# The last chunk of a down projection: high and low part of h stacked in 128 rows, two passes in place of three

**Profiler page.** One profiled execution on the slowest core, in us unless ns is written; L12 is line 12 of the kernel. 1 busy time (PEld: TensorE's weight loads), 2 busy tenths in 40 slices (PEclk: granted clock), 3 DMA queues, 4 the chain that ended last, 5 costly groups with the idle time before them and its releaser, 6 DMA issues.

```text
span 1944.9 us, 26655 instructions
## 1 busy us (share of the span) xinstructions
PE 1824.9 (94%) x10214; PEld 1023.1 (53%) x10214; DVE 887.3 (46%) x1342; ACT 430.2 (22%) x660; POOL 350.6 (18%) x261
## 2 busy tenths in 40 slices
PE   4898899888888969999999999999999999999998
PEld 2666644577767734444445444444545444444443
DVE  5688641668878864443443444344343311111111
ACT  3222110444444422222222222222222200000000
POOL 0222377212222211121111112111111000000000
PEclk9999999999999979999999999999999999999999
DMA  9242761479999953112111211212121321221220
GB/s 309 76 143 77 190 192 43 96 167 236 235 236 251 219 100 65 44 34 59 35 44 38 56 44 34 59 35 44 37 54 40 116 102 53 102 102 69 85 102 22
DMA packets 300527, 196.67 MB, mean 101 GB/s; under 512 B 260024, under 2 KB 274552, under 8 KB 298300
## 3 DMA queue, kind: packets, MB, share of 16 engines
q1 hardware_dynamic: 294236, 192.85, 39.2%
q10 hardware_dynamic: 6240, 3.15, 0.6%
HBM read 105.30 MB, written 50.80 MB: 80 GB/s over the span
## 4 chain that ended last, share of the span: by engine, by line
PE 51%; issue 32%; DVE 8%; POOL 4%; DMA 3%; ACT 1%; SPq 1%; POOLq 0%; DVEq 0%; ACTq 0%
PE psum L1276 49%; POOL arena L1016 2%; DMA arena<-in_x 2%; POOL small L942 1%; DVE arena L715 1%; PE psum L1485 1%; POOL arena L951 1%; DMA arena<-in_L_xattn_Wq 1%; DMA x_parts_scratch<-arena 1%; PE psum L1503 1%; PE psum L1269 1%; DVE arena L830 1%; DVE arena L495 1%; DVE small L684 0%; DVE small L410 0%
## 5 line engine op out<-in xcount | busy, mean ns | idle before, releaser
L1276 PE MATMUL psum<-arena 128*128 128x448 f16 (+9 forms) x9432 | 1753.0, 347 | 60.2 <-POOL arena L1016 15.7
L1276 PEld LDWEIGHTS psum<-arena 128*128 128x128 f16 (+5 forms) x9432 | 973.8, 106 | 820.5 <-issue 104.6
L1040 POOL TENSOR_TENSOR arena<-arena 128x1024 f16<-128x1024 f32 (+1 forms) x65 | 138.3, 2128 | 692.7 <-ACT arena L1218 692.7
L883 DVE SCALAR_TENSOR_TENSOR arena<-psum,small,arena 128x448 f32<-128x448 f32 x84 | 57.4, 684 | 409.0 <-PE psum L1276 409.0
L924 DVE SCALAR_TENSOR_TENSOR arena<-psum,small,arena 128x512 f32<-128x512 f32 x28 | 21.0, 750 | 333.1 <-PE psum L1276 320.9
L942 POOL TENSOR_TENSOR small<-small 112x1 f32<-112x1 f32 (+1 forms) x46 | 37.0, 804 | 588.5 <-DVE small L384 588.4
L1218 ACT ACTIVATE arena<-arena 128x1024 f16<-128x1024 f32 (+1 forms) x65 | 68.7, 1057 | 277.8 <-DVE arena L869 277.8
L1231 ACT ACTIVATE arena<-arena 128x448 f16<-128x448 f32 (+1 forms) x88 | 50.7, 576 | 291.9 <-DVE arena L883 291.9
L1016 POOL TENSOR_TENSOR arena<-arena 128x224 f16<-128x224 f32 x64 | 62.0, 969 | 144.4 <-ACT arena L1137 144.4
L889 DVE TENSOR_TENSOR arena<-arena 128x448 f16<-128x448 f32 (+1 forms) x88 | 55.0, 625 | 57.5 <-ACT arena L1231 57.5
L867 DVE TENSOR_TENSOR arena<-arena,psum 128x1024 f32<-128x1024 uint32 x65 | 79.4, 1221 | 2.6
(11 more groups left out here) (179 smaller groups left out, 750.0 us busy)
## 6 DMA issues: line engine op xcount, KB each, us to landing
h_scratch<-arena SPq DMA_DIRECT2D x88, 224.0 KB, 2.9
arena<-h_scratch SPq DMA_DIRECT2D x13, 1408.0 KB, 6.1
arena<-in_ctx SPq DMA_DIRECT2D x32, 512.0 KB, 4.5
arena<-in_x SPq DMA_DIRECT2D x32, 448.0 KB, 5.7
x_scratch<-arena SPq DMA_DIRECT2D x32, 448.0 KB, 3.5
arena<-in_L_ffn_down_qweight SPq DMA_DIRECT2D x21, 512.0 KB
x_parts_scratch<-arena SPq DMA_DIRECT2D x16, 448.0 KB, 5.5
arena<-in_ctx SPq DMA_DIRECT2D x16, 448.0 KB
```

What stands on the lines that cost most here:

```text
L883: dve.scalar_tensor_tensor(h_f[0:n, :], up[0:n, :], sc_u[0:n, :], g_act[0:n, :], ALU.mult, ALU.mult).then_inc(s_hf, 1)
L1040: pool.tensor_tensor(dst[1], src, dst[0], ALU.subtract).then_inc(s_wl, 1)
L1276: mm = pe.matmul(out, a, r, start=(k == 0), stop=(k == len(pairs) - 1))
```

**Old kernel.**

| | us |
|---|---|
| median of 3 runs | 1948.36 (1944.59 to 1948.92) |
| the profiled execution, its own time | 1946.6 |
| its span in the trace | 1944.9 |
| TensorE matmul busy | 1824.9 (94%) |
| VectorE busy | 887.3 (46%) |
| ScalarE busy | 430.2 (22%) |
| GpSimd busy | 350.6 (18%) |

**Task.**

```python
Wg = _dequant(gate_qweight, gate_scales, gate_qzeros, gate_g_idx)
Wu = _dequant(up_qweight, up_scales, up_qzeros, up_g_idx)
Wd = _dequant(down_qweight, down_scales, down_qzeros, down_g_idx)   # (2752, 1024)
h = jax.nn.silu(xf @ Wg) * (xf @ Wu)                                # (1792, 2752)
out = h @ Wd
# then: x = _layernorm(x + out)
```

**Modification.** In the last chunk the low part of h is stored not as a part of its own but in rows 64 to 127 of the high part's tile, under the 64 rows of the high part. The down weights of that chunk are made with rows 64 to 127 as a copy of rows 0 to 63 (the packed rows are loaded twice, and the selection of scales is doubled); their low part is zero in rows 64 to 127, written by a memset on GpSimd. The product then takes two passes over this chunk: high weights by the stacked tile, low weights by the stacked tile. Loads of a tile of h leave out the part that is no longer used.

```diff
# VectorE, selection of scales
-                step(dve.memset(sel_w[:, FF:FP].bitcast(U32), 0))
...
                 step(dve.tensor_scalar(sel_w[:, 0:FF], idx_w, row21, None, ALU.is_equal))
+                step(dve.tensor_scalar(sel_w[:, FF:FP], idx_w[:, FF - LASTC:FF], row21, None, ALU.is_equal))
# VectorE, unpacking
-                    dve.wait_ge(s_qd, 16 * (e + 1))
+                    dve.wait_ge(s_qd, 16 * (NI + 1) if is_last(e) else 16 * (e + 1))
# GpSimd
+            def low_part_of_last(q):
+                pool.wait_ge(s_wl, q)
+                pool.memset(wd[LASTC:P, NI - 1, 1, :], 0.0).then_inc(s_z, 1)
+                pool.wait_ge(s_z, 1)
+                pool.wait_ge(s_wh, q + 1)
+                pool.tensor_tensor(wd[0:LASTC, NI - 1, 1, :], wbuf[2][0:LASTC, :], wd[0:LASTC, NI - 1, 0, :],
+                                   ALU.subtract).then_inc(s_wl, 1)
...
-                low_part(down_no(i), wd_parts(i), 2)
+                if is_last(i):
+                    low_part_of_last(down_no(i))
+                else:
+                    low_part(down_no(i), wd_parts(i), 2)
# TensorE
-                    product(bk[2 * s + c], [(ht[s][:, i, a, :], wd[:, i, w, c * HALF:(c + 1) * HALF])
-                                            for i in range(NI) for w, a in PASSES]).then_inc(s_d, 1)
+                    cols = slice(c * HALF, (c + 1) * HALF)
+                    product(bk[2 * s + c], [(ht[s][:, i, a, :], wd[:, i, w, cols])
+                                            for i in range(NI - 1) for w, a in PASSES]
+                            + [(ht[s][:, NI - 1, 0, :], wd[:, NI - 1, w, cols]) for w in range(2)]).then_inc(s_d, 1)
# SyncE (DMA)
-                sp.dma_start(wbuf[2].bitcast(I32)[0:w, :], rows8.unsqueeze(1).to_broadcast([w // 8, 8, D])).then_inc(s_qd, 16)
+                for at in range(0, P, w):
+                    sp.dma_start(wbuf[2].bitcast(I32)[at:at + w, :], rows8.unsqueeze(1).to_broadcast([w // 8, 8, D])
+                                 ).then_inc(s_qd, 16)
...
+                        if is_last(i):
+                            of, to = of[0:LASTC], h_d[half, l * LASTC:(l + 1) * LASTC, NI - 1, 0, :].rearrange("t p c -> p t c")
+                        sp.dma_start(to, of).then_inc(s_ho[u], 16)
...
-                        sp.dma_start(ht[0][:, NI - 1], h_d[0, :, NI - 1]).then_inc(s_h0, 16)
+                        sp.dma_start(ht[0][:, NI - 1, 0], h_d[0, :, NI - 1, 0]).then_inc(s_h0, 16)
...
-                sp.dma_start(ht[s].rearrange("p i l c -> p (i l c)"),
-                             h_d[bass.ds(tile, 1)].rearrange("o p i l c -> p (o i l c)")).then_inc(s_ht[s], 16)
+                most = (2 * NI - 1) * P
+                sp.dma_start(ht[s].rearrange("p i l c -> p (i l c)")[:, 0:most],
+                             h_d[bass.ds(tile, 1)].rearrange("o p i l c -> p (o i l c)")[:, 0:most]).then_inc(s_ht[s], 16)
```

More of the change, by code:

```diff
@@ L305, in decoder_layer @@
         s_ga = sem("gather_in_psum"); s_wf = sem("weights_f32_ready"); s_dq = sem("dequant_step")
-        s_wh = sem("weights_hi_ready"); s_wl = sem("weights_lo_ready")
+        s_z = sem("no_low_part"); s_wh = sem("weights_hi_ready"); s_wl = sem("weights_lo_ready")
         s_uo = sem("last_up_copied"); s_gp = sem("gate_in_psum"); s_up = sem("up_in_psum")
@@ L1804, in chunk @@
                     for l in range(2):
-                        sp.dma_start(h_d[half, :, bass.ds(i, 1), l, :].rearrange("t p o c -> p t (o c)"),
-                                     h_st[:, l, u * NT // 2:(u + 1) * NT // 2].rearrange("p (t c) -> p t c", c=P)
-                                     ).then_inc(s_ho[u], 16)
+                        of = h_st[:, l, u * NT // 2:(u + 1) * NT // 2].rearrange("p (t c) -> p t c", c=P)
+                        to = h_d[half, :, bass.ds(i, 1), l, :].rearrange("t p o c -> p t (o c)")
+                        if is_last(i):
+                            of, to = of[0:LASTC], h_d[half, l * LASTC:(l + 1) * LASTC, NI - 1, 0, :].rearrange("t p c -> p t c")
+                        sp.dma_start(to, of).then_inc(s_ho[u], 16)
                     if u == 0 and isinstance(i, int) and i == NI - 1:
                         sp.wait_ge(s_ho[0], 32 * (NI + 1))
-                        sp.dma_start(ht[0][:, NI - 1], h_d[0, :, NI - 1]).then_inc(s_h0, 16)
+                        sp.dma_start(ht[0][:, NI - 1, 0], h_d[0, :, NI - 1, 0]).then_inc(s_h0, 16)
             store_x2(NB - 1, (NB - 1) % 2)
```

**Effect.** The edit hardly moved the run time (-0.24%).

| us | before | after |
|---|---|---|
| median | 1947.29 (1940.3 to 1952.59, 20 runs) | 1942.67 (1938.95 to 1945.13, 20 runs) |
| the profiled execution, its own time | 1946.6 | 1943.58 |
| its span in the trace | 1944.9 | 1941.9 |
| matmuls | 10214 | 10186 |
| mean granted clock over the span | 0.989 | 0.984 |

The ratio after to before is 0.9976, with a 95% interval from 0.9968 to 0.9985: 4.7 us faster, between 2.9 and 6.2. The lower mean clock after comes from stages ahead of the change: from 735 to 1930 us the granted clock is 1.00 in both traces.

The account below looks back on a forecast made before the run. The prediction took TensorE to bound the kernel where the change acts, in the down projection. It summed 1948.36 - 6.05 + 0.2 = 1942.5 us and said 1942.2 us, with 1938.8 to 1944.8 for 8 in 10.

Parts of the forecast that it names:

- A pass of 64 useful rows costs a whole one: Down projection, last chunk: matmuls with zero lower rows cost a full 0.216 us; removing 28 saves 6.05 us.
- Nothing in the down projection gives time back: Down projection: nothing waits on VectorE or loads, so nothing is given back there; the 7 us tail stays.
- the clock stays: Down projection: TensorE's granted clock, 1.00 in the kernel before, was taken as unchanged in the sum.
- The rival that was named: Down projection: clock falling from 1.00 to 0.98 adds 8 us, about 1950 us; slower had chance 0.03.
- The head of the stage moves by 0 to 1 us: Head of the down projection: second packed-weight load starts about 8 us before unpacking, memset fits GpSimd's idle time; 0 to 1 us.
- A second claim about the head: Head of the down projection: storing 64 rows instead of 128 and loading half back can only come earlier.
- 0.2 us for the head: Term added in the sum, 0.2 us, where the head of the down projection was put at 0 to 1 us.
- The forecast of 1942.2 us: Whole kernel: the sum of 1942.5 us, set a little lower because earlier times reached from 1944.59 to 1948.92.
- the base: Whole kernel before the change: 1948.36 us, the starting time from which the sum was made.
- The case forecast as the likeliest: Whole kernel: faster by over 0.2%, chance 0.83; within 0.2% had 0.14, slower 0.03.

**Why the prediction held, and which step missed.**

The main cause of the measured outcome is the removed pass: 28 matmuls that TensorE no longer runs in a stage that it alone bounds. With the pass taken out alone, the time from the issue of the last chunk's down weights to the last matmul fell from 415.30 to 409.26 us; the change as made brought it to 410.89 us, and the kernel from 1947.29 to 1942.67 us. Between the two numbers lies a wait of TensorE that the change itself made: the doubled load of packed weights holds up a small load that TensorE needs.

- **A pass of 64 useful rows costs a whole one, 28 x 0.216 = 6.05 us.** Right: 6.04 us in that run, and 1820 matmuls take 392.98 us where 1848 took 399.02 (1937.74 - 1538.72), 0.2159 us each in both. The Trainium skill, "TensorE: Matmul & The Clock Gate", section "Back-to-back issue gap", gives N / 2.4 + 2.5 ns for an isolated matmul at full clock, 215.8 ns for 512 columns; the 215.9 ns of this trace agree, though they are of a stream and not of an isolated matmul. The same section of the Trainium skill states about 131 ns for sustained streams of 512 columns; this stream of 1820 matmuls, with its weight loads beside them, took 215.9 ns each, and the measurement decides here.
- **Nothing in the down projection gives time back, and the clock stays.** Right: the granted clock is 1.00 over the stage before and after, full speed (2.4 GHz), and the tail is 7.16 us in both. The rival that was named, a lower clock since the lower 64 rows now multiply real weights, did not occur: the stage took 392.98 us with zeros there (the pass taken out alone) and 392.98 us with real weights (the changed kernel with the selection issued first).
- **The head of the stage moves by 0 to 1 us, since the second load of packed weights comes well ahead of its unpacking.** This step missed. It asked when the weights themselves are needed and not what is issued behind them on the same queue. Behind them came the small load with the selection of scales, which TensorE's last gather needs, and which in the kernel before landed by 1528.07 us for a gather at 1528.24. Doubling the load of weights ahead of it, as a second transfer of 64 rows, moved its issue 0.7 us back and its landing 1.9 us further, and TensorE, which in this stage has no spare time, waited 2.42 us. A gap of 0.69 us at the head of the down projection, where TensorE had waited for VectorE and GpSimd, was covered by the delay, so the net loss by those waits is 1.73 us, and by the whole stretch 1.64 us (410.89 against 415.30 - 6.05 = 409.25). With the double load put into the old kernel alone the stretch grew by 1.98 us; with the selection issued first in the changed kernel the wait was gone and the stretch was 409.33 us. A second claim about the head, that h's smaller store and load back can only come earlier, was wrong by little and without a price: the load back was issued 3.72 us after the stores in place of 3.51, off TensorE's path.
- **The term that was mis-sized is thus 0.2 us for the head, which measured 1.6.** The forecast of 1942.2 us stands only 0.5 us beside the measured 1942.67 because the base was taken too high, 1948.36 us from three runs, where 20 gave 1947.29. With that base the sum would have been 1947.29 - 6.05 + 0.2 = 1941.4 us. That the two errors nearly cancel is luck. The case forecast as the likeliest, faster by over 0.2%, is not secured either: 0.24% was measured, with an interval from 0.15 to 0.32%.

The trace of the old kernel held a warning, which is the name of the last releaser and not the size of the idle time. TensorE's weight loads for ten gathers of the old kernel, and what ended the idle time before them (us, times):

```profile
L1503 PEld LDWEIGHTS psum<-arena x40: 92/94/96, 1207.2 to 1528.3; 64*128 64x128 bf16 x40
...
  issue: 3.3, 9
  DMA arena<-down_selection_scratch: 0.4, 1
```

The 0.4 us in front of the last gather are no longer than in front of each of the nine others (3.3 / 9), and matmuls ran on through them, so nothing was lost there yet. But the landing of the selection was the last thing to come, at 1528.07 us for a gather at 1528.24. How thin that was varies: with the pass taken out alone, whose loads at this place are those of the old kernel, the selection landed 4.4 us after its issue, at 1527.52 us for a gather at 1528.19.

The small load's time from issue to landing depends on what is issued ahead of it. It took 3.8 us in the last chunk behind two stores of h (224 KB each) and no load of weights, 4.0 to 5.2 us with one load of weights just ahead of it (256 KB in the last chunk, 512 KB in the others), and 6.8 to 7.2 us with two loads of 256 KB. The Trainium skill, "DMA: Bandwidth & Descriptors", section "Queues, rings and completion order", has a reason that fits: "On each SDMA engine descriptors are consumed in ring order". Whether the ring or the traffic itself holds the small load back, no run here tells apart.

Two loads of 256 KB cost the selection more than one of 512 KB. In the traces the packets of a load of 64 rows run about 8 at a time and those of a load of 128 rows mostly 16, and the two loads of 64 rows took 4.85 us from first to last packet where one of 128 rows took 2.1 to 3.3. The Trainium skill, same page, section "Rules for kernel authors", advises one transfer of 128 partitions over two to disjoint halves of them. These numbers agree with that advice, and both issues together took 1.37 us of the queue's time against 0.69 for one. A single transfer that fills all 128 rows of the last chunk was not tried: these numbers point to the form of the two loads as the larger part of the wait, but no run shows it.

**What to carry to other kernels.**

Before a load is doubled, look at what is issued behind it on the same queue and who needs that: set the landing of each such load beside the start of its user in the old trace, since an engine that loses no time can still have a slack of only 0.2 us. Issue the small operand of the bounding engine first and the large one, needed later, behind it. Look at the form of a transfer and not only at its bytes. A gain of a few microseconds in a kernel whose runs scatter by ten is read from a stretch of the trace that begins just ahead of the change.

**What was not expected of the hardware.**

Half the rows did not make the subtraction on GpSimd shorter: the low part of 64 rows of 1024 took 2.12 us, and that of 128 rows 2.12 us. Half the rows did not make the load of packed weights shorter either: in the old kernel its 64 packets took 2.4 us, and the 128 packets of a load of 128 rows 2.1 to 3.3 us. The small load's time from issue to landing moved from 3.8 to 7.2 us with what was issued ahead of it, at an unchanged size of its own.
